# A Vision-Transformer tower with mixture of experts on one core: 0/1 slot matrices in the combine stage, expert rows weighted at the experts' output

**Trace summary.** One profiled execution on the slowest core, in us unless ns is written; L12 is line 12 of the kernel. 1 busy time (PEld: TensorE's weight loads), 2 busy tenths in 40 slices (PEclk: granted clock), 3 DMA queues, 4 the chain that ended last, 5 costly groups with the idle time before them and its releaser, 6 DMA issues.

```text
span 564.6 us, 12210 instructions
## 1 busy us (share of the span) xinstructions
PE 511.0 (91%) x4366; PEld 458.0 (81%) x4366; DVE 392.6 (70%) x931; ACT 255.1 (45%) x550; POOL 246.3 (44%) x215
## 2 busy tenths in 40 slices
PE   1699999997699989689879999999999999999897
PEld 1699999997356556478767799999999999999775
DVE  2488888886578757649974695958677695956353
ACT  2533544542477675135445763533435263633232
POOL 3334233245699774112243646455444446461000
PEclk9789999999899989979968999999999999999999
DMA  7407657649967766944001252212223222200054
GB/s 197 151 30 139 112 131 137 119 79 135 117 117 117 114 93 88 75 141 132 1 15 53 81 176 75 77 74 74 78 84 125 84 74 74 74 0 1 11 150 129
DMA packets 138854, 52.73 MB, mean 93 GB/s; under 512 B 111544, under 2 KB 133308, under 8 KB 138812
## 3 DMA queue, kind: packets, MB, share of 16 engines
q1 hardware_dynamic: 138812, 52.17, 42.1%
HBM read 38.01 MB, written 14.14 MB: 92 GB/s over the span
## 4 chain that ended last, share of the span: by engine, by line
PE 60%; DVE 13%; SPq 11%; DMA 7%; ACT 3%; issue 3%; POOL 2%; DVEq 0%; ACTq 0%
PE bank L1364 18%; PE bank L1351 17%; PE bank L425 6%; DMA xraw<-in_x 4%; SPq L205 4%; SPq L261 3%; PE bank L1503 3%; PE bank L413 3%; PE bank L1250 3%; PE bank L404 2%; PE bank L740 2%; DMA cN<-c_scratch 2%; POOL Kbd L227 2%; SPq L198 1%; DVE pT_lo L503 1%
## 5 line engine op out<-in xcount | busy, mean ns | idle before, releaser
L1351 PE MATMUL bank<-xin_hi,w_hi 128*128 128x324 f32 (+1 forms) x256 | 76.4, 298 | 0.3 <-ACT hidden L1389 0.2
L1351 PE MATMUL bank<-xin_lo,w_hi 128*128 128x324 f32 (+1 forms) x256 | 76.6, 299 | 0.0
L1351 PE MATMUL bank<-xin_hi,w_lo 128*128 128x324 f32 (+1 forms) x256 | 76.1, 297 | 0.0
L1364 PE MATMUL bank<-hidden_hi,w_lo 128*128 128x324 f32 (+1 forms) x256 | 75.7, 296 | 0.0
L1364 PE MATMUL bank<-hidden_hi,w_hi 128*128 128x324 f32 (+1 forms) x256 | 75.6, 295 | 0.0
L1364 PE MATMUL bank<-hidden_lo,w_hi 128*128 128x324 f32 (+1 forms) x256 | 75.5, 295 | 0.0
L227 POOL TENSOR_TENSOR Kbd<-mk,Kc 128x1152 f32<-128x1152 f32 x32 | 67.8, 2149 | 15.4 <-ACT Kc L693 13.4
L1438 DVE TENSOR_TENSOR hidden_lo<-hidden,hidden_hi 128x252 fp32r<-128x252 f32 (+1 forms) x128 | 74.1, 580 | 0.0
L1404 POOL TENSOR_TENSOR w_lo<-w2s,w_hi 128x256 fp32r<-128x256 f32 x64 | 53.6, 846 | 45.4 <-ACT w_hi L1385 45.2
L1389 ACT ACTIVATE hidden<-bank 128x252 f32<-128x252 f32 (+1 forms) x128 | 52.7, 412 | 43.0 <-DVE hidden_lo L1438 29.3
L1398 POOL TENSOR_TENSOR w_lo<-w1s,w_hi 128x512 fp32r<-128x512 f32 x28 | 45.0, 1640 | 48.3 <-ACT w_hi L1376 48.3
(11 more groups left out here) (153 smaller groups left out, 1257.2 us busy)
## 6 DMA issues: line engine op xcount, KB each, us to landing
w1s<-in_L_ffn_w SPq DMA_DIRECT2D x8, 1024.0 KB, 4.9
w2s<-in_L_ffn_w SPq DMA_DIRECT2D x8, 1024.0 KB, 5.4
xraw<-in_x SPq DMA_DIRECT2D x30, 216.0 KB
v_scratch<-vs SPq DMA_DIRECT2D x11, 216.0 KB
q_scratch<-qs SPq DMA_DIRECT2D x22, 108.0 KB, 4.2
k_scratch<-ks SPq DMA_DIRECT2D x22, 108.0 KB, 5.6
cN<-c_scratch SPq DMA_DIRECT2D x11, 216.0 KB
qst<-q_scratch SPq DMA_DIRECT2D x8, 288.0 KB, 4.7
```

The lines of the kernel that those rows point to most:

```text
L1351: last = nc.tensor.matmul(bank[i % 4][:, 0:HS[n]], w1p[a][:, k, m * P:(m + 1) * P], xp[b][:, k, OFF[n]:OFF[n] + HS[n]], start=(k == 0 and ...
L1364: last = nc.tensor.matmul(bank[4 + 2 * n + f][:, 0:HS[n]], w2p[a][:, m, f * P:(f + 1) * P], hp[b][:, m, OFF[n]:OFF[n] + HS[n]], start=(m = ...
```

**Old kernel.**

- time, median of 3 runs (range): 568.5 us (567.63 to 570.16)
- the profiled execution: its own time, and its span: 566.43 us, 564.6 us
- mean granted TensorE clock: 0.961
- busy: PE / DVE / ACT / POOL: 91% / 70% / 45% / 44%
- DMA queue q1, hardware_dynamic: 138812 packets, 42.1% of the time of 16 engines over the span
- DVE busy, 380 to 520 us (experts): 103.08 of 140 us, PE 140.00

**Computes.**

```python
# h: 64 images x 36 tokens x 256, after patch embedding and attention
x = layernorm(h)
probs = softmax(x @ gate_w)                       # 8 experts
top_p, top_idx = top_k(probs.T, 9)                # each expert takes 9 tokens of each image
xin = x[top_idx]                                  # 8 experts x (64*9) rows
y = gelu(xin @ w1[e]) @ w2[e]                     # 256 -> 1024 -> 256
y = y * top_p[..., None]
out = h + zeros.at[top_idx].add(y)                # back to the tokens' places
```

**Modification.** The weighted slot matrices are no longer stored to DRAM. Their transposes are kept in SBUF (in `x1b`, tile by tile). Each slot's weight is the sum over its column (`slot_sums`), stored as single elements to a small DRAM table `p_d` and read back for each expert, broadcast over the partitions (`pb`), to multiply the expert's output at its eviction. In the expert stage `mark_places` turns the kept matrices into 0/1 matrices in fp32r (`x1r`). The slots of a tile now lie together in `xinT`, so the copies to `ys` go. In the combine stage the transposed rows are split into high (ACT) and low (DVE) fp32r parts, and two single-pass matmuls by the 0/1 matrix replace the float32 one. The sums alternate between DVE alone and ACT with POOL.

```diff
-    spt_d = dram("spt_scratch", [NU * 2, TT, 2 * TT])
+    p_d = dram("p_scratch", [E * CAP, 3 * NT])
...
+        same = ExitStack()
+        x1b = sb(same, "x1b", [TT, 2 * NU, D])
+        same.close()
+
+        x1r = sbr(top, "x1r", [TT, 2 * NU, D])
...
-        spt = [c[:].rearrange("p u e -> p (u e)")[:, 0:4 * TT].rearrange("p (u t) -> p u t", u=2) for c in cN]
-        SPTs = [sb(top, f"SPTs{k}", [TT, 2, 2 * TT]) for k in range(2)]
-        xinT = sb(top, "xinT", [P, KD, E, SLOTS])
+        s_pc, s_pst, s_pb, s_hot = sem("slot_probs"), sem("slot_probs_stored"), sem("slot_probs_in"), sem("hot_places")
+        xinT = sb(top, "xinT", [P, KD, NT * TE])
+        pcol = sb(top, "pcol", [TT, NT, 2])
+        pb = sb(top, "pb", [P, CAP * 3 * NT])
...
+        def slot_sums(dve, t0, t1):
+
+            dve.wait_ge(s_stc, t1)
+            nc.vector.tensor_reduce(pcol[:, t0:t1, :], x1b[:, t0:t1, 0:TE].rearrange("p t (q k) -> p t q k", q=2), AX,
+                                    ALU.add).then_inc(s_pc, t1 - t0)
...
-            Sm = [sb(ctx, f"Sm{k}", [TT, E, TS]) for k in range(4)]
-            SP = [sb(ctx, f"SP{k}", [TT, E, TS]) for k in range(4)]
+            Sm = [sb(ctx, f"Sm{k}", [TT, 3, E, CAP]) for k in range(4)]
+            SP = [sb(ctx, f"SP{k}", [TT, 3, E, CAP]) for k in range(4)]
...
-                for j in range(NU):
-                    sp.wait_ge(s_stc, 2 * j + 2)
-                    sp.dma_start(spt_d[2 * j:2 * j + 2].rearrange("u p n -> p u n"), SPTs[j % 2][:]).then_inc(s_sts[j % 2], 16)
...
                 hot(6)
+                slot_sums(dve, 0, 4)
                 hot(7)
...
-                    w = slots_of(t)
-                    src = x_bank(t)[:, 0:2 * E * TS].rearrange("p (h e s) -> p h e s", h=2, e=E)[:, :, :, 0:w]
-                    nc.scalar.activation(xinT[:, :, :, t * TS:t * TS + w], src, ACT.Copy).then_inc(s_xc, 1)
+                    src = x_bank(t)[:, 0:2 * TE].rearrange("p (h s) -> p h s", h=2)
+                    nc.scalar.activation(xinT[:, :, t * TE:(t + 1) * TE], src, ACT.Copy).then_inc(s_xc, 1)
                     act.wait_ge(s_st, t + 1)
-                    if j >= 2:
-                        act.wait_ge(s_sts[j % 2], 16 * (j // 2))
-                    nc.scalar.activation(SPTs[j % 2][:, t % 2, :], st_ps, ACT.Copy).then_inc(s_stc, 1)
+                    nc.scalar.activation(x1b[:, t, 0:TE], st_ps, ACT.Copy).then_inc(s_stc, 1)
...
+            def load_slot_probs(sp, e):
+                src = p_d[bass.ds(e * CAP, CAP), :].rearrange("s i -> (s i)")
+                sp.dma_start(pb[:], src.partition_broadcast(P)).then_inc(s_pb, 16)
+
+            IMG_OF = (0, HS[0] // CAP, B)
+
+            def tokens_of(e, n):
+
+                return xinT[:].rearrange("p k (i e s) -> p k i e s", e=E, s=CAP)[:, :, IMG_OF[n]:IMG_OF[n + 1], e, :]
...
-                sp.wait_ge(s_sts[0], (NU + 1) // 2 * 16)
-                sp.wait_ge(s_sts[1], NU // 2 * 16)
-                for k in range(2):
-                    sp.dma_start(spt[k], spt_d[2 * k:2 * k + 2].rearrange("u p n -> p u n")).then_inc(s_spt[k], 16)
+                sp.wait_ge(s_pc, NT)
+                for c0, n, e0, img in ((0, 72, 0, 0), (72, 36, 0, 1), (108, 36, 4, 1), (144, 72, 0, 2)):
+                    q, r = c0 // TT, c0 % TT
+                    dst = p_d.rearrange("c (t i) -> i c t", i=3)[img, e0 * CAP:e0 * CAP + n]
+                    sp.dma_start(dst, pcol[r:r + n, :, q]).then_inc(s_pst, 16)
+                sp.wait_ge(s_pst, 4 * 16)
+                load_slot_probs(sp, 0)
...
+                    sp.wait_ge(s_yc, e * 4)
+                    load_slot_probs(sp, e)
...
+                def mark_places(e):
+
+                    n = NT - 3 * e if final(e) else 3
+                    if first(e):
+                        dve.wait_ge(s_pc, NT)
+                    nc.vector.tensor_scalar(x1r[:, bass.ds(e * 3, n), 0:TE], x1b[:, bass.ds(e * 3, n), 0:TE], 0.0, None,
+                                            ALU.is_gt).then_inc(s_hot, 1)
...
+                        if first(e) and i in (3, 5):
+                            slot_sums(dve, *((16, 20) if i == 3 else (20, 22)))
...
+                        if i == 12:
+                            mark_places(e)
...
+                    dve.wait_ge(s_pb, (e + 1) * 16)
...
-                            nc.vector.tensor_copy(xinT[:, f, bass.ds(e, 1), OFF[n]:OFF[n] + HS[n]],
-                                                  bank[4 + 2 * n + f][:, 0:HS[n]].unsqueeze(1)).then_inc(s_yc, 1)
+                            nc.vector.tensor_tensor(tokens_of(e, n)[:, f], bank[4 + 2 * n + f][:, 0:HS[n]].rearrange("p (i s) -> p i s", s=CAP),
+                                                    pb[:].rearrange("p (s i) -> p i s", s=CAP)[:, IMG_OF[n]:IMG_OF[n + 1], :],
+                                                    ALU.mult).then_inc(s_yc, 1)
...
         def combine():
             ctx = ExitStack()
+            yp = [parts(ctx, f"y{k}", [TT, 2, 2, D]) for k in range(3)]
+            os_ = [sb(ctx, f"os{k}", [TT, 2, D]) for k in range(3)]
+            YT, CB = (bank[0:2], bank[2:4], bank[4:6]), bank[6:8]
             ctx.close()
+
+            def turned(i, u):
+                return YT[i % 3][u][0:TT, :].rearrange("p (q e) -> p q e", q=2)
+
+            def combined(i):
+                return CB[i % 2][0:TT, :].rearrange("p (u e) -> p u e", u=2)
+
+            def out_free(eng, i):
+                if i >= 3:
+                    eng.wait_ge(s_ost[i % 3], i // 3 * 16)
 
...
+            def gpsimd(pool):
+                for i in range(1, NU, 2):
+                    pool.wait_ge(s_ev, (i + 1) // 2)
+                    nc.gpsimd.tensor_tensor(os_[i % 3][:], os_[i % 3][:], hb[:, 2 * i:2 * i + 2, :], ALU.add).then_inc(s_sump, 1)
             def tensor(pe):
+                def turn(i):
+                    if i >= 3:
+                        pe.wait_ge(s_yl, (i - 2) * 2)
                     for u in range(2):
                         for q in range(2):
                             for f in range(KD):
+                                c0 = (2 * i + u) * TE + q * TT
+                                last = nc.tensor.transpose(YT[i % 3][u][0:TT, q * D + f * P:q * D + (f + 1) * P],
+                                                           xinT[:, f, c0:c0 + TT], ident)
+                        last.then_inc(s_yt, 1)
+                def gathered(i):
+                    pe.wait_ge(s_yl, (i + 1) * 2)
+                    if i >= 2 and i % 2 == 0:
+                        pe.wait_ge(s_sumv, i // 2)
+                    if i >= 2 and i % 2 == 1:
+                        pe.wait_ge(s_ev, (i - 1) // 2)
                     for u in range(2):
                         for q in range(2):
+                            for k in range(2):
+                                last = nc.tensor.matmul(CB[i % 2][0:TT, u * D:(u + 1) * D],
+                                                        x1r[:, 2 * i + u, q * TT:(q + 1) * TT],
+                                                        yp[i % 3][k][:, u, q, :], start=(q == 0 and k == 0), stop=(q == 1 and k == 1))
                     last.then_inc(s_comb, 1)
+                pe.wait_ge(s_yc, E * 4)
+                turn(0)
+                turn(1)
+                pe.wait_ge(s_hot, E)
+                for i in range(NU):
+                    if i + 2 < NU:
+                        turn(i + 2)
+                    gathered(i)
             def scalar(act):
+                def high(i):
+                    if i >= 3:
+                        act.wait_ge(s_comb, i - 2)
                     for u in range(2):
+                        act.wait_ge(s_yt, 2 * i + u + 1)
+                        nc.scalar.activation(yp[i % 3][0][:, u], turned(i, u), ACT.Copy).then_inc(s_yh, 1)
+                def evict(i):
+                    act.wait_ge(s_comb, i + 1)
+                    out_free(act, i)
+                    nc.scalar.activation(os_[i % 3][:], combined(i), ACT.Copy).then_inc(s_ev, 1)
+                high(0)
+                high(1)
+                for i in range(NU):
+                    if i + 2 < NU:
+                        high(i + 2)
+                    if i % 2 == 1:
+                        evict(i)
             def vector(dve):
+                def low(i):
                     for u in range(2):
+                        dve.wait_ge(s_yh, 2 * i + u + 1)
+                        nc.vector.tensor_tensor(yp[i % 3][1][:, u], turned(i, u), yp[i % 3][0][:, u], ALU.subtract).then_inc(s_yl, 1)
+                def add(i):
                     dve.wait_ge(s_comb, i + 1)
+                    out_free(dve, i)
+                    nc.vector.tensor_tensor(os_[i % 3][:], combined(i), hb[:, 2 * i:2 * i + 2, :], ALU.add).then_inc(s_sumv, 1)
+                low(0)
+                low(1)
+                for i in range(NU):
+                    if i + 2 < NU:
+                        low(i + 2)
+                    if i % 2 == 0:
+                        add(i)
```

(135 more changed lines are left out.)

**Forecast.** TensorE was taken to bound both stages the change touches. From 568.5 us, less 11 (combine), less 1 (mix), plus 6 (TensorE's standstill), came 562.5 us, forecast as 562 us, range 555 to 569 us.

**Outcome.** The kernel now needs 1.9% more time.

The changed kernel is slower: 579.35 us (577.62 to 581.09), beside 569.33 us for the kernel before on the same chip. The ratio is 1.0193, with a 95% interval of 1.0145 to 1.0241. 562 us had been forecast.

The account below looks back on a forecast made before the run.

Parts of the forecast that it names:

- The combine stage is bound by TensorE, takes 25 us instead of 36.5 us, and gains 11 us: Combine stage: TensorE wants 1.9 us for each of 11 units, 21 us, with some 4 us to fill and store.
- The wait for the weight stores in mix goes, about 1 us: Mix stage: the wait for the weight stores no longer occurs, a gain of 1 us.
- The second expert's w1 is held back by the element stores: SyncE's queue, inside expert 0: w1 waits for slot sums and 4752 single-element packets, going out near 341 us, before 325.5 us.
- The elements take 8 us plus 2 us, at the kernel's mean packet of 27 ns on one engine: SyncE's queue, ahead of the second expert's w1: 4752 packets take 8 us over 16 engines, plus 2 us.
- TensorE stands still about 6 us, once: Before the second expert: w1's load and split end near 353 us against a need near 347 us, costing 6 us.
- The strongest way to slower is an element at 60 ns, 572 us: Element stores: a packet takes twice the mean, w1 comes 10 us later still; chance of slower by over 0.5%: 0.11.
- DVE's additions fit in its idle quarter: Expert stage: DVE's added work fits the quarter of its time that is idle; no time was added to the sum.

**Why the prediction was wrong.**

The main cause of the slowdown: the changed kernel writes its 4752 slot weights to DRAM as single 4-byte elements 12 bytes apart, and that takes 24.4 us, inside the first expert. Everything behind it in SyncE's queue is late, and TensorE stands still 20.4 us before the second expert and then runs 5 us at the lower clock. With the same weights stored in 216 runs of 88 bytes the kernel took 558.02 us, 0.977 of the kernel before; with four such stores alone put into the kernel before, it took 591.49 us, 19.7 us more, and TensorE stood still 15.7 us.

- *The combine stage is bound by TensorE, takes 25 us instead of 36.5 us, and gains 11 us.* Right: 25.7 us, a gain of 10.8 us. A unit takes 0.93 us of matmuls and 0.88 us of transposes, where 1.0 and 0.9 had been worked out; DVE and ACT kept up. That the stage came out within 1 us is partly luck: the 11 units want 19.9 us and not 21, and filling and storing take 5.8 us and not 4, as the last sum waits for an output buffer.
- *The wait for the weight stores in mix goes, about 1 us.* It is gone from the chain. Its worth can't be read off: the experts started 2.6 us earlier, but this start differed by up to 9.6 us between the profiles.
- *The second expert's w1 is held back by the element stores.* The mechanism was right, and the place too: the sums were ready at 328.4 us (forecast 331), in both cases 9.6 us after the first expert's start.
- *The elements take 8 us plus 2 us, at the kernel's mean packet of 27 ns on one engine.* This is the step that failed. They took 24.4 us, 14.4 us more; less the same 2 us, and over 16 engines, that is 22.4x16/4752 = 75 ns for each. Two things are in it: the packets' own time, 50 ns each on the mean (a DMA share of 0.61 over these 24.4 us, times 16 engines, over 4752; their times can overlap), and an end of 5.8 us, from 347.0 to 352.8 us, in which the share was 0.03 and the queue still waited for the last to land. The mean came from packets of other forms. With elements 128 bytes apart in DRAM the same number took 9.1 us, so the 10 us would have been right for those.
- *TensorE stands still about 6 us, once.* It was once, and 20.4 us: the stores' 14.4 us came through unshortened. That it would start again at a granted clock of 0.50 was not in the sum, 2.8 us. The forecast's sum of 562.5 us with both put right is 562.5 + 14.4 + 2.8 = 579.7 us, against 579.35 us measured. That they are so close is partly luck, as errors cancel: the first expert took 1.0 us longer, which is not in it, and the experts started 2.6 us earlier where 1 us was in it.
- *The strongest way to slower is an element at 60 ns, 572 us.* This is what happened, at 75 ns counted the same way, and with the clock on top. It was given too little chance, as nothing in the profile before showed how long writes of single elements take: a term on the critical path that rests on a mean over other packets should have widened the range.
- *DVE's additions fit in its idle quarter.* Right from the second expert on. In the first, DVE's slot sums (0.96 and 0.53 us) stand in the chain of waits, and it took 27.5 us instead of 26.4. With the weights stored in rows the eight experts took 207.5 us against 206.7 us.

A second way for the late stores to cost time had been left out. With the second expert's weights issued ahead of the stores the kernel still took 572.61 us, as DVE waited for the slot weights with the first expert's eviction and TensorE stood still 11.8 us behind it. Moving the loads alone would not have saved the change, though in that run the slot weights were read back 3.5 us later after the first expert's start than in the changed kernel, which may be a part of the 11.8 us.

The Trainium skill, "DMA: Bandwidth & Descriptors", section "Rules for kernel authors", says that a strided last dimension becomes one descriptor per element and should be made contiguous. The trace agrees with the first, 4801 packets in the 24.4 us of the 4752 elements, and the runs with the advice: 3.7 us with the weights stored in rows. The same page's "Specifications" puts the size for full rate at 512 bytes and says that smaller transfers are read, modified and written. All the stores here lie below that, and stores of the same size and number differ by almost three times with where they are written (26.6 us for elements 12 bytes apart, 9.1 us for elements 128 bytes apart), so the size alone does not give the time.

**What to carry to other kernels.**

A small table that is written element by element into a tight layout can cost more than a large transfer (24.4 us here, beside 7.1 us for the 1 MB of w1): look at its access pattern on the DRAM side, and turn the layout in SBUF so that each partition writes one run (24.4 us became 3.7 us here, for two more small DVE instructions an expert). Whatever stands behind a waited-for store in the same queue inherits its delay, and so does every engine that takes the stored values in order; follow both before moving one. And where the sum rests on the cost of one transfer that no row shows, measure it or widen the range.

**What the runs showed of the hardware.**

- 4752 stores of 4 bytes, from first issue to the queue's next entry: 24.4, 26.6 and 26.8 us (the last beside a load of 1 MB) where they lie 12 bytes apart in a table of 19 KB, 9.1 us where each has 128 bytes of its own (a table of 608 KB); 7.6 us with 64 bytes each at the same places. Whether the nearness of neighbours or the small table does it was not told apart.
- In the kernel after, the DMA share of the 16 engines was 0.03 from 347 to 352.8 us and 0.00 from 350 us on, while the queue went on only at 352.8 us: the last landings were awaited with the engines all but idle. With the same stores alone in the kernel before it was 0.01 from 351 to 357.6 us.
- After a standstill of 20.4 us TensorE was granted 0.50 for the next 5 us of dense matmuls, which followed each other every 0.27 us and not every 0.15 us. The Trainium skill, "TensorE: Matmul & The Clock Gate", Part 1, has the clock fall to half when the engine idles; the trace agrees, with 0.50 in the idle stretch and behind it.
